# Values before double scores, latent copies before exponentials, and even rows normalised by ScalarE

### What is the reference?

```python
xn = layernorm(x, ln_x_g, ln_x_b)            # the context rows, 1601 x 128 a batch
ln = layernorm(latents, ln_l_g, ln_l_b)
q = ln @ Wq
k, v = split(concatenate((xn, ln), axis=1) @ Wkv)
sim = einsum('bhid,bhjd->bhij', q, k)        # masked keys get -max
attn = softmax(sim, axis=-1)
out = einsum('bhij,bhjd->bhid', attn, v) @ Wout
return layernorm(out, ln_o_g, ln_o_b)
...
x = x + _L0_xattn_ref(ctx_1024, _layernorm(x, axis=-1), mask_BxS2_bk0, ...)
```

### Which lines change?

Three things change. In a wide step at t = 2, TensorE makes the values of t = 0 ahead of the two score tiles and no longer behind them and the step's first jobs; ScalarE makes the copies of the latent sums (line 1201) ahead of that step's first exponential and no longer between the two. In the plan `WINDOW`, the rows of an even batch are normalised by ScalarE with scale and offset, at t = 5, as those of an odd one were already, and no longer by VectorE at t = 6; for this GpSimd makes `rstd` of an even batch at t = 2 and no longer at t = 5, and `less_mean` and `offset` for it too. ScalarE also takes the jobs at half steps of t = 0 ahead of the copy of the context sums.

```diff
@@ -173,7 +173,7 @@
 
 
 WHOLE = Plan(0, ({0}, {0}), dict(
-    STATS=[{14: (0, 5), 15: (5, 9), 16: (9, 13)}] * 3, AGGR=[17] * 3, RSTD=[18] * 3, XHAT=20, XHAT_ODD=20, MASK=21,
+    STATS=[{14: (0, 5), 15: (5, 9), 16: (9, 13)}] * 3, AGGR=[17] * 3, RSTD=[18] * 3, XHAT=20, XHAT_ACT=20, MASK=21,
     START=dict(QP=[-3, -3], QC=[-2, -2], QL=[-1, -1], T=[0.5, 1.5, 2.5, 3.5], MAX=[11 + m // 3 + 0.5 * (m % 3 > 0) for m in range(32)], MT=23),
     ODD=dict(T=[0.5, 1.5, 2.5, 3.5], MAX=[11 + m // 3 + 0.5 * (m % 3 > 0) for m in range(32)], MT=23),
     NEXT=dict(QP=[5.5, 6.5], QC=[24.5, 26.5], QL=[33.5, 35.5]),
@@ -183,7 +183,7 @@
     VBLK=29, KEXP=30, SC=34, ALIBI=[35, 37], SMAX=37, SHIFT=38, EXP=40, PT=[41, 43], PT_OUT=[42, 44],
     PV=45, CX=47, CXT=48, CXT_OUT=49, WO=50, X2=51, P2=51))
 WINDOW = Plan(N - 400, ({0, 1, 2, 3, 4}, {0, 1, 2, 3, 4}), dict(
-    STATS=[{1: (0, 4)}, {0: (0, 4)}, {4: (0, 4)}], AGGR=[1, 0, 4], RSTD=[5, 2, 5], XHAT=6, MASK=5, XHAT_ODD=5,
+    STATS=[{1: (0, 4)}, {0: (0, 4)}, {4: (0, 4)}], AGGR=[1, 0, 4], RSTD=[2, 2, 5], XHAT=6, MASK=5, XHAT_ACT=5,
     START=dict(QP=[-3, -3], QC=[-2, -2], QL=[-1, -1], T=[-2.5], MAX=[1, 1, 2, 2, 3, 3, 4, 4], MT=4.25),
     ODD=dict(T=[0], MAX=[2.5, 3.5, 4, 4, 4.5, 5, 5.5, 5.5], MT=6), AHEAD=[15.5],
     NEXT=dict(QP=[0, 0.5], QC=[1.5, 6.5], QL=[8.5, 9.5]),
@@ -589,6 +589,14 @@
 
             return (k * plan.STEPS + t) % RING
 
+        def rows_by_act(plan, n, par):
+
+            return par == 1 or (plan is WINDOW and happened(n))
+
+        def offsets_made(plan, n):
+
+            return n if plan is WINDOW else (n + 1) // 2
+
         def background(plan, i, since, s, tail):
 
             for back in range(2):
@@ -893,12 +901,12 @@
                 if t == at["RSTD"][2 if isinstance(n, int) and n < 2 else par]:
                     pool.wait_ge(s_ctx_moments, n + 1)
                     g.tensor_tensor(ve[:, 0:CH], mv[:, 0:CH, 1], epsrow[:, 0:CH], ALU.add).then_inc(s_ctx_ve, 1)
-                    if par == 1:
+                    if rows_by_act(plan, n, par):
                         g.tensor_tensor(less_mean[:, 0:CH], mv[:, 0:CH, 0], minus[:, 0:CH], ALU.mult).then_inc(s_ctx_less, 1)
                     pool.wait_ge(s_ctx_ve, n + 1)
                     g.tensor_tensor(rstd[:, 0:CH], ve[:, 0:CH], nhalf[:, 0:CH], ALU.pow).then_inc(s_ctx_rstd, 1)
-                    if par == 1:
-                        pool.wait_ge(s_ctx_less, (n + 1) // 2)
+                    if rows_by_act(plan, n, par):
+                        pool.wait_ge(s_ctx_less, offsets_made(plan, n))
                         pool.wait_ge(s_ctx_rstd, n + 1)
                         g.tensor_tensor(offset[:, 0:CH], less_mean[:, 0:CH], rstd[:, 0:CH], ALU.mult).then_inc(s_ctx_offset, 1)
                 if t == at["MASK"]:
@@ -1138,12 +1146,12 @@
                         for odd in range(2):
                             a.activation(heads_of(qkl_h, job.index, odd), by_batch(both[odd]), ACT.Copy).then_inc(s_qk_hi, 1)
 
-            def rows_normalised(plan, n, t):
-
-                if t == plan.at["XHAT" if isinstance(n, int) and n < 2 else "XHAT_ODD"]:
-                    act.wait_ge(s_ctx_offset, (n + 1) // 2)
+            def rows_normalised(plan, n, par, t):
+
+                if t == plan.at["XHAT" if isinstance(n, int) and n < 2 else "XHAT_ACT"]:
+                    act.wait_ge(s_ctx_offset, offsets_made(plan, n))
                     for c in range(plan.CH):
-                        op = a.activation(raw[:, 1, c, 0:127], raw[:, 1, c, 0:127], ACT.Identity, scale=rstd[:, c:c + 1], bias=offset[:, c:c + 1])
+                        op = a.activation(raw[:, par, c, 0:127], raw[:, par, c, 0:127], ACT.Identity, scale=rstd[:, c:c + 1], bias=offset[:, c:c + 1])
                     op.then_inc(s_xhat_ready, 1)
 
             def wide_probs(plan, i, k, t, part):
@@ -1257,26 +1265,32 @@
                     prep(plan, None, False, t + 0.5)
                     if t == -1:
                         latents_first(0)
-                    rows_normalised(plan, 1, t)
+                    rows_normalised(plan, 1, 1, t)
 
                 def body(i, since, last):
                     for s in range(2 * plan.STEPS):
                         k, t = divmod(s, plan.STEPS)
                         b = i * 2 + k
-                        probs(plan, i, k, t, 0)
+                        if not plan.wide(t):
+                            probs(plan, i, k, t, 0)
                         for h in range(2):
                             if t == LAG + min(h, plan.LAT - 1):
                                 copy_latents_part(plan, b, i, k, h)
+                        if plan.wide(t):
+                            probs(plan, i, k, t, 0)
                         probs(plan, i, k, t, 1)
                         background(plan, i, since, s, self_exp)
                         prep(plan, i, last, s)
+                        if t == LAG - 2 and plan is WINDOW:
+                            prep(plan, i, last, s + 0.5)
                         if t in (LAG - 2, LAG - 1) and (since or k == 1):
                             copy_context_part(plan, b - 1, i - 1 + k, 1 - k, t - LAG + 2)
                         if s == plan.at["MOVE"]:
                             move_latents(i)
-                        prep(plan, i, last, s + 0.5)
-                        if k == 1 and not last:
-                            rows_normalised(plan, b + 2, t)
+                        if t != LAG - 2 or plan is WHOLE:
+                            prep(plan, i, last, s + 0.5)
+                        if not last and (k == 1 or plan is WINDOW):
+                            rows_normalised(plan, b + 2, k, t)
                         background(plan, i, since, s, tail)
                         if since < 2:
                             late_weights(s + 2 * plan.STEPS * since)
@@ -1704,15 +1718,18 @@
                     for s in range(2 * plan.STEPS):
                         k, t = divmod(s, plan.STEPS)
                         b = i * 2 + k
+                        sooner = plan.wide(t) and t == LAG
+                        if sooner:
+                            values(plan, i, k, t - LAG)
                         for u in (t, t + 1) if plan.wide(t) else (t,):
                             if not plan.wide(t) or plan.steps[t][1] == 0:
                                 scores(plan, i, k, u)
                         prep(plan, i, last, s)
                         if plan is WHOLE:
                             background(plan, i, since, s, before_self_scores)
-                        if t >= LAG:
+                        if t >= LAG and not sooner:
                             values(plan, i, k, t - LAG)
-                        elif since or k == 1:
+                        elif t < LAG and (since or k == 1):
                             values(plan, i - 1 + k, 1 - k, t - LAG + plan.STEPS)
                         prep(plan, i, last, s + 0.25)
                         if plan is WINDOW:
@@ -1944,7 +1961,7 @@
 
             def rows_normalised(plan, n, par, t, c0, c1):
 
-                if t == plan.at["XHAT"] and par == 0:
+                if t == plan.at["XHAT"] and not rows_by_act(plan, n, par):
                     if c0 == 0:
                         dve.wait_ge(s_ctx_rstd, n + 1)
                     for c in range(c0, c1):
```

### What did one profiled run look like?

How to read it: one execution, slowest core, us unless ns; L and a number is a source line. 1 busy time by engine, 2 the same in 40 slices (tenths; PEclk the granted TensorE clock), 3 DMA queues, 4 the chain that set the end, 5 groups by cost and what they waited for, 6 DMA issues and landing times.

```text
span 842.1 us, 22342 instructions
## 1 busy us (share of the span) xinstructions
PE 755.2 (90%) x7122; PEld 417.6 (50%) x7122; DVE 592.4 (70%) x1399; ACT 575.9 (68%) x894; POOL 529.6 (63%) x681
## 2 busy tenths in 40 slices
PE   5598989999999898999999998989999999998766
PEld 4334544545455554545554555545454545454523
DVE  5767676767676867767676778686776767574677
ACT  5478686776858586867768686868677776853252
POOL 3356667676768667585767686775867675856122
PEclk9699999999999999999999999999999999999797
DMA  6202323121211202121212112111212021210001
GB/s 189 59 21 65 95 63 80 32 67 44 57 56 53 59 21 63 33 79 32 70 39 59 53 53 59 38 46 33 79 33 78 30 68 45 55 31 18 3 2 51
DMA packets 95820, 44.42 MB, mean 53 GB/s; under 512 B 66500, under 2 KB 87848, under 8 KB 95656
## 3 DMA queue, kind: packets, MB, share of 16 engines
q1 hardware_dynamic: 95728, 43.93, 19.0%
q10 hardware_dynamic: 56, 0.05, 0.0%
HBM read 24.20 MB, written 3.34 MB: 33 GB/s over the span
## 4 chain that ended last, share of the span: by engine, by line
PE 60%; issue 11%; DVE 10%; POOL 9%; ACT 7%; DVEq 1%; DMA 1%; ACTq 1%; POOLq 0%; SPq 0%
PE banks L1536 13%; PE banks L1499 6%; PE banks L1503 5%; PE banks L1501 5%; PE banks L1454 4%; PE banks L1616 4%; PE banks L1471 3%; ACT arena L1201 2%; POOL p L884 2%; PE banks L1651 2%; PE banks L1430 2%; POOL p L882 2%; PE banks L1633 2%; DVE raw L1951 2%; PE banks L1470 2%
## 5 line engine op out<-in xcount | busy, mean ns | idle before, releaser
L1536 PE MATMUL banks<-p,xv 128*128 128x512 f16 (+1 forms) x768 | 182.7, 380 | 27.7 <-ACT arena L1201 15.5
L1986 DVE TENSOR_REDUCE mx<-banks 128x1 f32<-128x464 f32 x256 | 154.7, 637 | 61.4 <-PE banks L1471 60.7
L884 POOL TENSOR_TENSOR p<-arena,p 128x1024 f16<-128x1024 f32 x64 | 136.3, 2130 | 80.0 <-ACT arena L1162 80.0
L1157 ACT ACTIVATE p<-banks,maskbias 128x1024 f16<-128x1024 f32 x96 | 107.0, 1114 | 114.8 <-PE banks L1503 114.0
L888 POOL TENSOR_TENSOR p<-arena,p 128x512 f16<-128x512 f32 x64 | 73.6, 1159 | 84.6 <-ACT arena L1177 84.6
L1162 ACT ACTIVATE arena<-banks,maskbias 128x1024 f32<-128x1024 f32 x96 | 107.1, 1116 | 4.2 <-POOL p L882 3.0
L1536 PEld LDWEIGHTS banks<-p,xv 128*128 128x128 f16 (+1 forms) x768 | 54.9, 97 | 92.2 <-issue 30.2
L882 POOL TENSOR_TENSOR p<-arena,p 128x512 f16<-128x512 f32 x64 | 72.6, 1155 | 32.4 <-ACT arena L1162 32.2
L1499 PE MATMUL banks<-qkc_h,xtT_h 128*128 128x512 f16 (+1 forms) x256 | 86.3, 388 | 0.0
L1501 PE MATMUL banks<-qkc_l,xtT_h 128*128 128x512 f16 (+1 forms) x256 | 85.0, 379 | 0.0
L1503 PE MATMUL banks<-qkc_h,xtT_l 128*128 128x512 f16 (+1 forms) x256 | 85.0, 379 | 0.0
(11 more groups left out here) (287 smaller groups left out, 1693.5 us busy)
## 6 DMA issues: line engine op xcount, KB each, us to landing
arena<-den_dram SPq DMA_DIRECT2D x62, 128.0 KB, 3.2
qkc_h<-arena SPq DMA_DIRECT2D x30, 256.0 KB, 2.4
qkc_l<-arena SPq DMA_DIRECT2D x30, 256.0 KB, 2.5
raw<-in_ctx SPq DMA_DIRECT2D x32, 192.0 KB, 2.3
lt<-lt_dram SPq DMA_DIRECT2D x60, 32.0 KB, 2.1
arena<-in_L_xattn_Wkv SPq DMA_DIRECT2D x1, 1024.0 KB, 8.2
raw<-in_ctx SPq DMA_DIRECT2D x64, 8.0 KB, 1.9
ltT_dram<-x_all SPq DMA_DIRECT2D x4, 256.0 KB, 2.8
```

Of the source, the lines that this page charges most:

```text
L884: g.tensor_tensor(p_halves[:, slot:slot + 2, 1, :], p_all[:, :, :], p_halves[:, slot:slot + 2, 0, :], ALU.subtract).then_inc(s_p_lo, 2)
L1157: a.activation(p_halves[:, slot:slot + 2, 0, :], score_pair[:, :].rearrange("p (a b) -> p a b", a=2), ACT.Exp, bias=bias)
L1536: op = mm(bk[:, :], halves_of[at, row, :], p_halves[at, slot, prob, :], start=tile < 2 and n == 0, stop=last and n == 2)
L1986: v.tensor_reduce(mx[:, hq_tile, part:part + 1], bk[:, 0:width], AX.X, ALU.max).then_inc(s_jobs_taken, 1)
```

### How long did it take before?

| | |
|---|---|
| time, median of 3 runs | 842.04 us (840.11 to 843.12) |
| the profiled execution | 843.85 us, span 842.1 us |
| granted TensorE clock, mean | 0.974 |
| busy share of the span: PE, DVE, ACT, POOL | 90%, 70%, 68%, 63% |
| TensorE's loads of weights (PEld, beside PE) | 50% |
| chain that ended last: PE, issue, DVE, POOL, ACT | 60%, 11%, 10%, 9%, 7% |

### What did the forecast say?

TensorE was taken to bound the loop; 1.15 + 0.25 - 0.1 = 1.3 us a pair over 13 to 14 full pairs gives 17 to 18 us of 842 us, less one or two: 825 us, range 817 to 836 us.

### Did it help?

Faster: a run takes 2.5% less time than it did.

The kernel after takes 820.28 us (819.76 to 823.01, 4 runs) against 842.08 us (840.11 to 843.12, 4 runs): a ratio of 0.975, 95% interval 0.9722 to 0.9779. It is 21.8 us faster. The profiled execution took 823.01 us with a span of 821.2 us; the mean granted clock was 0.976.

The account below looks back on a forecast made before the run.

Parts of the forecast that it names:

- TensorE bounds the loop, and only its waits can be gained: Loop: TensorE busy 43.89 us of a 46.5 us pair; only what fills its idle 2.6 us can gain.
- The wait of 1.15 us ahead of the transposes goes whole: Even batch: TensorE's transposes wait for a bank VectorE frees late; the whole 1.15 us a pair was booked as gain.
- It goes because the rows leave VectorE for an idle ScalarE, while GpSimd's work "only moves": Even batch: without 3.97 us of row normalisation VectorE frees the bank at once; GpSimd's work moves to a step with room.
- the booked size: Ahead of the even batch's transposes: a gain of 1.15 us a pair.
- ScalarE takes the rows for nothing: Even batch, t = 5: ScalarE, idle for 3.79 us just before, takes the rows at no cost.
- Values and copies first give 0.25 us in the even batch, as the next scores become the wait: Even batch's first wide step: 0.25 us gained of a 1.20 us wait, since the next scores need the second exponential.
- In the odd batch the same order loses perhaps 0.1 us: Odd batch: self-attention matmuls (1.11 us) already fill the gap and ScalarE is busy; no gain, perhaps 0.1 us lost.
- the feared way to a slower kernel: Wide steps: values first hold up scores, copies delay exponentials by 1.07 us; near 854 us; chance of slower 0.07.
- The sum: A pair of the loop: 1.15 + 0.25 - 0.1 = 1.3 us gained.
- the 13 to 14 booked: Whole kernel: 13 to 14 full pairs gain, of sixteen, as first and last are less regular; 17 to 18 us.
- the one or two us set aside for waits just behind: Whole kernel: one or two of the 17 to 18 us gained would be lost to waits standing just behind.

### Why was the prediction right, and where it was not?

The main cause of the 21.8 us is a collision between VectorE and GpSimd that the change took away. Before, GpSimd made the even batch's `rstd`, the scale of its rows (about 1.3 us with its helper), late, just ahead of two long operations, and so the first of them (1.90 us) ran into VectorE's four row normalisations; those took 3.97 us and not the 1.09 us that they take undisturbed, and the fourth stood until the second long operation was done. VectorE freed a bank late, and TensorE's transposes waited for it. This happened in thirteen of the sixteen pairs. The number that shows it: with nothing changed but the step of `rstd`, the kernel took 824.23 us (0.979 of before), 18 of the 21.8 us, and the longest row fell from 2254 to 340 ns. And with the whole change in place but eight operations of the rows' shape put back on VectorE, so that they reach into GpSimd's second long operation, it took 842.42 us again.

- **TensorE bounds the loop, and only its waits can be gained.** Right. Its busy time in a pair hardly changed (43.5 to 43.3 us), and a pair fell from 46.12 to 44.43 us. The busy shares of VectorE (fewer) and ScalarE (more) had no say.
- **The wait of 1.15 us ahead of the transposes goes whole.** Right in kind, a little small. Transposes came 1.31 us sooner after the last double scores. The record counts idle time from the modelled end of the matmul in front (0.82 us for three that are followed after 0.65 us when nothing waits), so it hides 0.16 us of such a wait.
- **It goes because the rows leave VectorE for an idle ScalarE, while GpSimd's work "only moves".** This is the step that failed. The move to ScalarE alone can't be credited: moving GpSimd's `rstd` alone, with the rows still on VectorE, gave 44.81 us a pair, and moving both gave 44.80 us. The 3.97 us were read as the work of four rows, and 2.88 us of them were waiting for GpSimd. The step that was waved through was enough by itself, and with it the rows' move was not needed for the time. That the booked size came out all the same is luck as far as this step goes: the change held both moves. What the rows' move gives with `rstd` left late was not run.
- **ScalarE takes the rows for nothing.** Right: it is busy 35.4 us of a 44.4 us pair, about 1.7 us more than before, and with the rows moved a pair is as short as with `rstd` alone made early, so no wait of TensorE came of it.
- **Values and copies first give 0.25 us in the even batch, as the next scores become the wait.** Right: with this part of the change alone the even batch was 0.26 us shorter, and a wait of 0.96 us ahead of those scores stood in the trace.
- **In the odd batch the same order loses perhaps 0.1 us.** The net was 0.0: 0.21 us gained in the wide step, 0.21 us lost on its two sides. The values put first didn't hold up the scores, which was the feared way to a slower kernel: alone this part took 838.94 us against 842.06 us, ratio 0.9964.
- **ScalarE's order of half-step jobs** wasn't priced at all; the pair is 0.1 us shorter with it (44.53 us without, 44.43 us with).
- **The sum**, 1.3 us a pair, was 1.69: 0.16 us of wait hidden in the records, 0.1 us not priced, 0.1 us of a loss that didn't come. The 21.8 us are worth 12.9 full pairs, a little under the 13 to 14 booked, and the one or two us set aside for waits just behind were not lost. 825 us forecast, 820.28 us measured, inside 817 to 836 us.

The Trainium skill has the rule that bears on it, in "SBUF — State Buffer", section "Who interferes with whom": a `tensor_scalar` of VectorE in a two-port mode and a GpSimd operation contend for one pair of ports, whoever issues first has it for the whole instruction, and the other stands still. The traces agree on the standing still: single rows took up to 2254 ns beside a GpSimd operation of 2.13 us and 326 ns without one, and the row that had stood ended 0.08 us after it (428.02 and 427.94). That it is the ports that hold them, and that the rows run in such a mode, no run here shows by itself. By the same section `tensor_reduce` never contends on this chip; VectorE's reductions of scores took at most 0.64 us each in all of these traces, also where they began beside GpSimd's long operations, and the small one that makes `negm` from `mx` kept its 0.17 us.

The end and the start of the kernel had no part in it: from the first copy of the row of maxima to the last it was 711.9 us before and 691.1 us after, 20.7 of the 20.9 us between the two profiled executions. Open remains whether the early `rstd`, with values and copies first and the half-step order, but without ScalarE's rows, reaches 820 us; its parts add up to about that, but it was not run.

### What carries over to other kernels?

Before an operation's recorded time is taken as its cost, compare its shortest record with its mean: 326 ns against 917 ns hinted that most of VectorE's 3.97 us was standing still, and the neighbour's row says for whom. Then moving the neighbour's short operation can give all that moving the work to another engine gives. A stand-in for a removed cost is only a test if it meets the same neighbours: four operations of the rows' shape, put back on VectorE, ran in GpSimd's pause and showed nothing. When an order is changed around a wait, look at what waits next: putting the values first took away a wait of 1.20 us and gained 0.26 us.

### What did the runs show that was not expected?

Four 128x127 float32 row operations took 1.09 us in GpSimd's pause; eight of them took 4.03 us when they outlasted it, which moved the whole kernel from 820 to 842 us. From the start of one of these operations to the start of the next pass 0.25 us, and each is recorded as 0.33 us. GpSimd lost little: its low probabilities took 2.20 us in place of 2.14 us where they began while VectorE was amid the eight operations, in thirteen of fifteen cases; that this is the same block seen from the other side was not tested. Not every VectorE operation is held: the one that frees the bank of the transposes took 1.41 us beside GpSimd's operation of 2.14 us in the kernel after, and 1.40 us behind that operation in the kernel before. One more operation of the rows' kind is still hit in the kernel after (line view; min/median/max in ns). In the profiled pair it began at 430.92, inside a GpSimd operation that ends at 431.91, and ended at 431.99, again 0.08 us behind it. Two thirds of its time look like the same wait, which no run took away:

```profile
L2032 DVE TENSOR_SCALAR xh<-x,smv,srs x16: 347/1073/1166, 119.0 to 766.8; 128x128 f32<-128x128 f32 x16
```
